# A fused attention and mixture-of-experts layer: eight of sixteen shared-expert tiles moved ahead of the routed ones

## What was changed

- The 16 shared tiles are cut in two. Tiles 0 to 7 run first, ahead of the routed ones (EARLY = 8); tiles 8 to 15 run last.
- The pieces of the last half batch, which stood alone, are placed between the chunks of the early tiles by tables for PE, DVE and ACT (PE_AT, DVE_AT, ACT_AT); the routing (route_tiles, route_rows) comes on DVE at early tiles 4 and 6. The x of the first two early tiles is loaded and transposed during the last attention steps.
- The shared weights are split first and stay in SBUF with experts 0 and 1 (HELD = 3). The late experts come back one per early tile.
- An early tile stores h2 + shared into h2_d. Its routed rows are added later: each of the eight late tiles, after its own four adds, makes four more for an early tile whose rows lie in `base` (add_routed), and stores it. Eight loads fill `base` ahead of the late tiles.
- The copy of Gelu's result to its high part (Ghi) moves from DVE to ACT. The combine stage gathers into four buffers instead of two.

```diff
-EARLY = 3
+HELD = 3
+EARLY = 8
+LATE0 = EARLY + RT
+TILES = RT + FT
+PE_AT = {7: [("c_rms", 0), ("c_rms_apply", 0), ("c_turn", 0)], 9: [("c_project", 0)], 11: [("c_turn", 1)],
+         13: [("c_project", 1)], 22: [("c_norm", 0), ("c_norm_apply", 0), ("c_turn2", 0)], 24: [("c_logits", 0)],
+         25: [("c_turn2", 1)], 27: [("c_logits", 1)], 31: [("c_top2", 0), ("c_slots", 0)]}
+DVE_AT = {(0, 0): [("c_rms_apply", 0)], (0, 3): [("c_turn", 0)], (1, 1): [("c_project", 0)], (1, 3): [("c_turn", 1)],
+          (1, 4): [("c_project", 1), ("c_norm", 0)], (2, 3): [("c_norm_apply", 0)],
+          (3, 1): [("c_turn2", 0)], (3, 3): [("c_logits", 0), ("c_turn2", 1)],
+          (3, 4): [("c_logits", 1), ("c_top2", 0)], (4, 3): [("c_slots", 0)]}
...
     @block.sync
+        for p in range(EARLY):
+            if p + 1 < EARLY:
+                load_hb(p + 1, p + 1)
+            if p + 2 < EARLY:
+                sp.wait_ge(fT_ps, p + 1)
+                load_x(p + 2, p + 2)
+            if p + 2 < NE - 1:
+                load_late(p + 2)
+            store_tile(p, h2_d, p)
+            if p == 1:
+                beside(0, BATCH, LAST_HALF, more=False)
+            if p == 4:
+                sp.wait_ge(slots_known, 2 * BATCH)
+                load_late(NE - 1)
+                sp.wait_ge(stored, 32 * 2 * BATCH)
+                sp.dma_start(bpj, bproj.rearrange("(a e) d -> a (e d)", a=1).broadcast_to([P, NE * D])
+                             ).then_inc(bp_in, 16)
+            if p == 5:
+                sp.wait_ge(texp_rdy, 2)
+                sp.wait_ge(scat, 16 * 2 * TT)
+                load_tokens(0, 0)
+                load_tokens(0, 1)
...
+        load_hb(LATE0, LATE0 - RT)
+        sp.wait_ge(f_y, LATE0)
         for s in range(2):
+            sp.wait_ge(yo_out[s], 16 * first_late(s))
+        for n in range(EARLY):
+            sp.dma_start(base[:, n], h2_d[rows_of(n), :].rearrange("(h p) d -> p h d", p=P)).then_inc(base_in, 16)
+        for p in range(LATE0, TILES):
+            if p + 2 < TILES:
+                load_late_x(p + 2)
+            if p + 1 < TILES:
+                load_hb(p + 1, p + 1 - RT)
+            store_tile(p, out_rows, p - RT)
+            n = p - LATE0
+            sp.wait_ge(joined, n + 1)
+            sp.dma_start(out_rows[rows_of(n), :].rearrange("(h p) d -> p h d", p=P), base[:, n]
+                         ).then_inc(joined_out, 16)
...
     @block.gpsimd
+        for c in range(FT):
+            n = c // 2
+            T = EARLY + n if c % 2 == 0 else n
+            if c >= 4:
+                if c % 2 == 0:
+                    pool.wait_ge(f_yo, LATE0 + n - 1)
+                else:
+                    pool.wait_ge(joined, n - 1)
...
     @block.vector
+        def add_routed(t, c, acc, signal, each):
+            T = t - RT if c % 2 == 0 else c // 2
+            dve.wait_ge(yg_in[c % 4], 64 * (c // 4) + 64)
+            for k in range(2):
+                for h in range(2):
+                    ins = dve.scalar_tensor_tensor(acc[:, h, :], yg[:, c % 4, h, k, :],
+                                                   gate[:, k, 2 * T + h:2 * T + h + 1], acc[:, h, :],
+                                                   ALU.mult, ALU.add)
...
+            add_routed(t, 2 * (t - LATE0), yo[:, s], f_yo, comb_passed)
+            if t == LATE0:
+                dve.wait_ge(base_in, 16 * EARLY)
+            add_routed(t, 2 * (t - LATE0) + 1, base[:, t - LATE0], joined, comb_passed)
...
+        for t in range(EARLY):
+            split_gelu(t // 2, t % 2, DVE_AT)
+            if t:
+                finish((t - 1) // 2, (t - 1) % 2, True)
+                beside(0, BATCH, DVE_AT.get((t, 4), ()))
+            if t == 4:
+                route_tiles()
+            if t == 6:
+                route_rows()
+            if t + 2 < EARLY:
+                take_xT((t + 2) // 2, t % 2)
...
     @block.tensor
+        pe.wait_ge(w_step, 3 * 4 * HELD)
+        pe.wait_ge(e_done, NU * BATCH)
+        w_s = slot_of(SHARED) * EW
+        up(0, 0, w_s, pace)
+        for t in range(EARLY):
+            if t + 1 < EARLY:
+                up((t + 1) // 2, (t + 1) % 2, w_s, pace)
+            if t + 2 < EARLY:
+                turn((t + 2) // 2, t % 2, True)
+            if t == 0:
+                pe.wait_ge(y_done, NG * BATCH)
+            down(t // 2, t % 2, w_s, pace)
+            if t == EARLY - 2:
+                pe.wait_ge(taken[6], fills.n[6])
+                turn(EARLY // 2, 0)
+        turn(EARLY // 2, 1)
+        pe.wait_ge(texp_rdy, 2)
+        pe.wait_ge(late_in, 16 * 4 * (NE + 1 - HELD))
+        up(EARLY // 2, 0, weights_of(EARLY // 2, 0, False))
```

More of the change, by code:

```diff
@@ L336, in build @@
     yo_out = [sem("y_stored0"), sem("y_stored1")]
-    yg_in = [sem("routed_rows_landed0"), sem("routed_rows_landed1")]
+    yg_in = [sem(f"routed_rows_landed{u}") for u in range(4)]
+    base_in, joined, joined_out = sem("early_rows_landed"), sem("early_rows_joined"), sem("early_rows_stored")
     hb_in = [sem("h2_landed0"), sem("h2_landed1")]
@@ L470, in _, with load_late, rows_of, load_x @@
         batch(BATCH - 1, after=False)
-        def load_late(e, landed):
+        def load_late(e):
             for q in range(4):
-                dst = wts[:].rearrange("p (n s c) -> p n s c", s=2, c=PART)[:, 2 * e + q // 2, :,
+                dst = wts[:].rearrange("p (n s c) -> p n s c", s=2, c=PART)[:, 2 * slot_of(e) + q // 2, :,
                                                                            (q % 2) * 1024:(q % 2 + 1) * 1024]
[L476 to L487, removed]
+                sp.dma_start(dst, wl_d[slot_of(e) - HELD, q]).then_inc(late_in, 16)
+        out_rows = out.rearrange("b s d -> (b s) d")
+        def rows_of(T):
+            return bass.ds(T * TS, TS)
+        def load_x(p, T):
+            sp.dma_start(X[:, p % 2], fs_d[rows_of(T), :].rearrange("(h p) c -> p h c", p=P)
+                         ).then_inc(Xs_in[p % 2], 16)
+        def load_hb(p, T):
+            sp.dma_start(hb[:, p % 2], h2_d[rows_of(T), :].rearrange("(h p) d -> p h d", p=P)
+                         ).then_inc(hb_in[p % 2], 16)
+        def store_tile(p, dst, T):
+            sp.wait_ge(f_yo, p + 1)
+            sp.dma_start(dst[rows_of(T), :].rearrange("(h p) d -> p h d", p=P), yo[:, p % 2]
+                         ).then_inc(yo_out[p % 2], 16)
         def load_tokens(i, s):
@@ L541, in _, with load_late_x @@
-        out_rows = out.rearrange("b s d -> (b s) d")
+        def load_late_x(p):
+            sp.wait_ge(fT_ps, p - 1)
+            load_x(p, p - RT)
         store_routed(RT // 2 - 1, 0)
-        load_x(RT // 2, 1)
-        load_x(RT // 2 + 1, 0)
+        load_late_x(LATE0)
+        load_late_x(LATE0 + 1)
         store_routed(RT // 2 - 1, 1)
         store_routed(RT // 2, 0)
[L547 to L551, removed]
@@ L558, in _ @@
+        for s in range(2):
+            sp.wait_ge(yo_out[s], 16 * ((TILES + 1 - s) // 2))
+        sp.wait_ge(joined_out, 16 * EARLY)
     @block.gpsimd
@@ L570, in _ @@
         pool.dma_start(slot_d.rearrange("(p t) a -> p (t a)", p=P), zeros).then_inc(slot0, 16)
-        chunks = [(e, q) for e in range(NE + 1) for q in range(4)]
+        chunks = [(e, q) for e in [SHARED] + list(range(NE)) for q in range(4)]
         def load(n):
@@ L626, in gather @@
             t = 2 * i + s
-            if not (isinstance(t, int) and t < 2):
-                pool.wait_ge(fT_ps, t - 1)
+            pool.wait_ge(fT_ps, EARLY + t - 1)
             pool.wait_ge(slot_in[s], 16 * i + 16)
@@ L662, in gather_pair @@
                     pool.indirect_dma_start(
[L663 to L671, removed]
+                        out=yg[:, c % 4, h, k, :], out_offset=None, in_=ys_d,
+                        in_offset=bass.IndirectOffsetOnAxis(ap=idxj[:, c % 4, 2 * h + k:2 * h + k + 1], axis=0)
+                    ).then_inc(yg_in[c % 4], 16)
     @block.scalar
@@ L744, in _, with gelu @@
         batch(BATCH - 1, after=False)
[L745 to L751, removed]
+        def gelu(i, s, shared, between=None):
             t = 2 * i + s
@@ L755, in gelu, with high @@
             else:
-                e = act.value_load(texp[0:1, bass.ds(t, 1)], min_val=0, max_val=NE - 1)
+                e = act.value_load(texp[0:1, bass.ds(t - EARLY, 1)], min_val=0, max_val=NE - 1)
+            def high(v):
+                r = slice(2 * v, 2 * v + 2)
+                act.wait_ge(f_g, UJ * t + v + 1)
+                if v == 0 and not (isinstance(t, int) and t < 2):
+                    act.wait_ge(f_y, t - 1)
+                act.copy(Ghi[:, s, r, :], G32[:, r, :]).then_inc(f_hi, 1)
             for v in range(UJ):
@@ L765, in gelu @@
                 ins.then_inc(f_g, 1)
-        gelu(0, 0, False)
-        gelu(0, 1, False)
-        with act.Fori(1, RT // 2) as i:
+                if v:
+                    high(v - 1)
+            high(UJ - 1)
+            if between is not None:
+                beside(0, BATCH, between)
```

(187 more changed lines are left out.)

180 lines of the change are left out of this document (75 added, 105 removed).

## The computation

```python
h = einsum('bhid,oi,od->bho', x, weighted_sum, weight)      # token mixing, batch 4 x 512 x 256
h = concatenate([h, txt], axis=1)                           # 4 x 1024 tokens of width 256
h = h + attn(layernorm(h))    # 16 heads, 4 kv heads, head_dim 16, causal, rms-normed q and k, rotary,
                              # ternary weights, rms norm ahead of the output projection
h = h + ffn(layernorm(h))

def ffn(x):                                                 # 4096 tokens
    shared = gelu(x @ Wfc_s + bfc_s) @ Wproj_s + bproj_s    # 256 -> 1024 -> 256
    p, i = top_k(softmax(x @ Wr), 2); p = p / sum(p)        # 8 experts, 2 of them per token
    routed = sum over the two of p * (gelu(x @ Wfc[e] + bfc[e]) @ Wproj[e] + bproj[e])
    return shared + routed
```

## The kernel as it stood

| | |
|---|---|
| median of 3 runs | 1490.44 us (1471.94 to 1503.63) |
| span of the profiled execution (the page's time for it) | 1491.8 us |
| PE busy | 1185.8 us (79%) |
| DVE busy | 814.9 us (55%) |
| ACT busy | 634.3 us (43%) |
| POOL busy | 533.9 us (36%) |

### Profiler output for the unedited kernel

One profiled execution on the slowest core, in us unless ns is written; L12 is line 12 of the kernel. 1 busy time (PEld: TensorE's weight loads), 2 busy tenths in 40 slices (PEclk: granted clock), 3 DMA queues, 4 the chain that ended last, 5 costly groups with the idle time before them and its releaser, 6 DMA issues.

```text
span 1491.8 us, 30730 instructions
## 1 busy us (share of the span) xinstructions
PE 1185.8 (79%) x10327; PEld 845.3 (57%) x10328; DVE 814.9 (55%) x1561; ACT 634.3 (43%) x1052; POOL 533.9 (36%) x481
## 2 busy tenths in 40 slices
PE   3418587757698788977697149999999999999997
PEld 3215333335243454334233038999989999899996
DVE  5683756636255472566532415455454544558776
ACT  1207476525477566775674022332323233232331
POOL 7999999862002020011102222222222222034332
PEclk9759898879899799998898569999999999999999
DMA  5225344444000200001003631111111111134342
GB/s 179 71 68 173 113 137 146 142 99 30 1 29 1 73 29 1 30 1 44 1 29 88 223 117 50 51 42 49 49 48 51 46 52 43 43 107 130 109 131 88
DMA packets 64882, 108.64 MB, mean 73 GB/s; under 512 B 14968, under 2 KB 39104, under 8 KB 64672
## 3 DMA queue, kind: packets, MB, share of 16 engines
q1 hardware_dynamic: 46864, 57.30, 13.1%
q0 software_dynamic: 17936, 50.25, 11.2%
HBM read 71.97 MB, written 35.55 MB: 72 GB/s over the span
## 4 chain that ended last, share of the span: by engine, by line
PE 64%; DVE 18%; ACT 6%; issue 5%; DMA 4%; another core or an unknown queue 2%; SPq 1%; POOL 1%; ACTq 0%; DVEq 0%; POOLq 0%
PE ps L1372 19%; PE ps L1387 19%; PE ps L1298 7%; PE ps L1284 6%; ACT wts L734 3%; PE ps L1212 2%; PE ps L1224 2%; PE ps L1351 2%; DMA work<-txt 2%; PE ps L1228 2%; PE ps L1234 1%; PE ps L1249 1%; PE ps L1287 1%; DVE work L852 1%
## 5 line engine op out<-in xcount | busy, mean ns | idle before, releaser
L763 ACT ACTIVATE work<-ps,bfc_t 128x256 f32<-128x256 f32 x440 | 184.3, 470 | 404.2 <-PE ps L1372 404.2
L734 ACT ACTIVATE wts<-ps 128x1024 f32<-128x1024 f32 (+3 forms) x384 | 291.6, 812 | 90.1 <-PE ps L1287 52.1
L1372 PE MATMUL ps<-work,wts 128*128 128x256 f16 x2640 | 298.9, 274 | 0.0
L1387 PE MATMUL ps<-wts,work 128*128 (+1 forms) x2640 | 297.0, 273 | 0.0
L1372 PEld LDWEIGHTS ps<-work,wts 128*128 (+1 forms) x2640 | 259.2, 98 | 31.0 <-issue 0.2
L1387 PEld LDWEIGHTS ps<-wts,work 128*128 128x128 f16 x2640 | 256.1, 98 | 28.7
L1284 PE MATMUL ps<-wts 128*128 128x512 f16 (+3 forms) x768 | 202.8, 351 | 59.6 <-ACT wts L734 47.3
L1284 PEld LDWEIGHTS ps<-wts 128*128 128x128 f16 x768 | 73.2, 103 | 187.1 <-ACT wts L734 139.7
L1298 PE MATMUL ps<-wts 128*32 128x512 f32 (+3 forms) x1536 | 175.8, 529 | 3.8 <-issue 3.8
L1102 DVE COPY work<-ps 128x1024 f16<-128x1024 f16 x55 | 38.0, 692 | 224.0 <-PE ps L1351 188.2
L610 POOL COPY scat_idx<-posi 128x8 int32 x8 | 4.0, 504 | 430.7 <-DVEq L1001 430.7
(11 more groups left out here) (178 smaller groups left out, 1330.0 us busy)
## 6 DMA issues: line engine op xcount, KB each, us to landing
wl_d<-split POOLq DMA_DIRECT2D x48, 256.0 KB, 2.7
wts<-wl_d SPq DMA_DIRECT2D x24, 512.0 KB, 11.2
ys_d<-stage SPq DMA_DIRECT2D x39, 256.0 KB, 2.0
work<-x SPq DMA_DIRECT2D x16, 512.0 KB, 4.9
stage<-L_ffn_Wfc POOLq DMA_DIRECT2D x16, 512.0 KB, 4.6
stage<-L_ffn_Wproj POOLq DMA_DIRECT2D x16, 512.0 KB, 4.7
fs_d<-wts SPq DMA_DIRECT2D x8, 512.0 KB
h_d<-work SPq DMA_DIRECT2D x8, 512.0 KB
```

Of the source, the lines that this page charges most:

```text
L734: act.activation(pbuf[:, u % 4, :, 0:w], ps[:, 2 * (u % 2):2 * (u % 2) + 2, 0:w], ACT.Exp, scale=HD ** -0.5).then_inc(e_done, 1)
L763: ins = act.activation(G32[:, j, :], ps[:, v, a * TS:(a + 1) * TS], ACT.Gelu_apprx_tanh, bias=bfc_t[:, bass.ds(e * FJ + j, 1)], scale=1.0 ...
L1372: ins = pe.matmul(ps[:, v, a * TS:(a + 1) * TS], wts[:, bass.ds(w0 + (wpart * PART + o), P)], XT[:, s, 2 * xpart + c, :], start=n == 0, st ...
L1387: ins = pe.matmul(ps[:, 4 + s, h * D:(h + 1) * D], g[:, s, j, h * P:(h + 1) * P], wts[:, bass.ds(w0 + (2 + wpart) * PART + j * D, D)], sta ...
```

## A guess before measuring

Where the change acts, the kernel was taken as bound by latency, with PE nearly idle for 76.6 us. Sum: 1490 - 79 + 6 + 5 + 25 + 3 = 1450 us; predicted 1452 us, range 1430 to 1480.

## Timing with the edit

Change in run time: +1.4%.

The kernel became slower: 1502.35 us (median of 20 runs) beside 1483.36 us (20 runs of the kernel before), ratio 1.0136, 95% interval 1.0101 to 1.0171. The ratio compares the faster executions of both kernels only, and the profiled execution of the changed kernel is one of its longer ones. It spans 1513.8 us; that of the kernel before spans 1491.8.

A forecast was written before the change was run, and what follows sets the result against it.

The forecast's parts named there:

- Eight tiles into the 77 us gap: Between attention and first routed tile: eight shared tiles fill PE's gap, returning 79 us; pieces cost 6, x waits 5.
- Waits for x behind 2 MB of late weights at 5 us: Early stage: x loads queue behind 2 MB of late weights per tile, costing 5 us in all.
- The late loop (join, load of x, turn): Late tiles: x loads only after the join; nearly 4 us stall for five tiles, 19 us, plus 6 for the first.
- the join lies in this loop: Late tiles: SyncE loads the x of the tile two ahead only after routed rows are added to two tiles.
- The tail "grows by 3 us": End of the kernel: the tail grows by 3 us.
- the routing chain of 46 us: Slot matmuls to first routed tile: starting some 42 us into the early stage, it ends near 895, before the early tiles.
- The forecast's way to a slower kernel: Early and late tiles: DVE's order holds tiles 5 us, weights delay x, gathers stall 8 us; about 1505 us; slower 0.05.

The follow-up runs named there:

- both moves of x: Changed kernel with SyncE's x loads of early and late shared tiles each issued one tile earlier: 1449.5 us, ratio 0.9884 to the kernel before.

## Looking back

### Why the prediction was wrong

The forecast was 1452 us, from 1430 to 1480, against 1490 for the kernel before; the changed kernel took 1502 against 1483. The forecast gave 0.31 to a time within 2% of the kernel before, which is where it came out (1.4% slower), and 0.05 to a slowdown above that. The main cause of the slowdown is the order of loads on SyncE: the x of each shared tile is issued only two tiles ahead, behind a store that must first wait for the tile before (and for its join too, the adds for an early tile, in the late stage). The kernel before issued x three tiles ahead and had no such wait. PE stood idle 27 us for x in the early stage (first early tile's matmuls to the first routed tile's, 131.2 us) and 33 us in the late one (end of the routed tiles' matmuls to the end, 135.3 us), and ran the matmuls after each stall slowly. So the filled gap returned 28 us and the late stage took 45.7 more. With nothing moved but these loads, one tile earlier, the kernel's ratio to the one before went from 1.0136 to 0.9884 (0.9796 to 0.9972). Its 1449.5 us are no late hit for the forecast: the kernel before took 1471.13 us on that chip.

Below, the pieces are the small products that finish the last half batch of the attention; a tile's turn is the transposes of its x on PE, its up and down are its two products of 5.24 us each.

- **Eight tiles into the 77 us gap: the mechanism was right, its yield was not.** The forecast had 79 us returned, less 11. The traces give 28. Of the missing 40, 24 are idle PE (29.4 us of it, 26.7 of them for x, 5 forecast), 8 are the pieces and the slow matmuls (14.4 us where 6 were forecast), 5 lie between the last attention matmul and the first early one, where PE waits for DVE's last copy and transposes its sums, and the last 2 are the slow first matmuls of the routed tiles, which count in the next stage; that one shortened by 0.4 us.
- **"Waits for x behind 2 MB of late weights at 5 us": this step failed, 26.7 us measured.** It counted the time of the data and not SyncE's order. The load for a tile stands behind the store of an earlier one, which waits for DVE's result; that leaves it 5.24 us, one up, until PE asks. At tile 7 it also stood behind the last expert's weights and the biases' broadcast, whose issue alone took SyncE 6.3 us: 16.6 us of idle PE. With the x loads a tile earlier all of these waits went and the stage fell from 131.2 to 114.1 us.
- **The late loop (join, load of x, turn) was foreseen and sized too small: 25 us forecast, 45.7 measured.** The waits themselves are 33.4 us: the first one, behind the loads of early rows, 10.1 (6 forecast), the other five 4.7 each (nearly 4; the forecast's own terms, 5.6 + 3.1 - 5.24, give 3.5). Measured, the terms are 5.5 us on DVE, 0.4 to issue the joined store and 4.1 for the load to land, where 3.1 were forecast. The other 12.3 us are a term that the sum lacked: after each stall PE is in part at the lower clock. A down then takes 6.5 to 7.7 us instead of 5.24 and a turn 0.6 to 1.04 instead of 0.45; the granted clock of the stage is 0.74 to 0.91 where the routed tiles have 1.00. The Trainium skill, "TensorE: Matmul & The Clock Gate", Part 1, says the low clock is the default and activity releases it, with 1.2 and 2.4 GHz as its two levels. The traces agree: with x early, and no stall above 2 us, the granted clock is 1.00 and the same matmuls average 273 ns instead of 309.
- **That the join lies in this loop was right.** With its adds left out, and all loads in their places, the late stage shortened by 15.2 us.
- **The tail "grows by 3 us" was wrong: 8.3 us both times.** The last tile's four more adds are there (2.0 us), but in the kernel before DVE first waited 1.8 us after PE's end for the last tile's h2 rows (the attention's result, to which it adds), and in the changed one it starts after 0.2.
- **That the routing chain of 46 us ends before the early tiles was nearly true in the changed kernel (PE waits 1.0 us there), but only because those were late.** The slot matmuls, the last on PE before the tokens are sorted to experts, came 56 us into the stage and not 42. With x early PE waits 8 to 15 us for the first routed rows: from the slot matmuls to the first routed tile's turn it takes 53.7 us and took 44.9 before. With the slot matmuls at the same time in both traces, SyncE comes to the token loads 8 us later than before, behind the last expert's weights and the biases, and a load of 1 KB lands in 10 us where it took 1.9; the gathers behind it win 7 of these 16 us back.
- **The forecast's way to a slower kernel had half of it.** It blamed DVE's mixed order, the weights and the gathers together. Its 1505 us lie near the measured 1502, but by luck: two of its three terms were not there. DVE's order shows no wait above 2 us once the early tiles run. The doubled gathers are a floor of the late stage (6 us per four gathers, sixteen sets, 96 us in a stage that took 89.6 in the kernel before), but in the changed kernel they hid behind the longer loop. With the loop gone, 20 us of them came to light: without the gathers and adds for the early tiles, which leaves their routed part out of the output, the stage took 88.2 us instead of 108.1, and the ratio fell to 0.9734.

In one account: set on the profile of the kernel before, 1491.8 us, the forecast's sum gives 1451.8; the profile of the changed kernel has 1513.8, 62.0 more. Of these 4.8 are the attention's, 39.9 the early stage's and 20.7 the late one's; 3 go off for the tail that did not grow, and 0.4 for the routed tiles.

### What to carry to other kernels

When work is moved into a gap, follow its loads on the queue that issues them, in program order: a load behind a store that waits for a result is late by that wait, whatever the bandwidth. Count from "when can it be issued" to "when is it asked for", issue it as soon as its buffer is free, and compare how many tiles ahead the old loop issued it (here three, and two after the change). A stall of PE is to be priced with the slow matmuls behind it, here a third on top of the waits (12.3 on 33.4 us); and look for what the old loop hid, since work squeezed from sixteen tiles into eight needs its engine (here GpSimd) to have twice the room.

### What the runs showed of the hardware that was not expected

- Issuing a DMA from SyncE, 0.4 to 0.6 us in most rows, took 6.32 us for the 1 MB broadcast of the biases in the changed kernel. With both moves of x it took 5.48 us, and the plain load of 256 KB right behind it 6.14. The traces show no wait of SyncE in front of either. What holds the issue was not tested.
- A 1 KB load of token numbers landed in 1.7 to 2.1 us in the kernel before. In the three kernels with the early x moved, where it followed the weights and the broadcast, the slowest took 9.8, 9.9 and 10.8 us.
- In the run with both moves PE stood 4.9 us in the middle of an early tile's up with no releaser in the trace, while these loads were outstanding. Its cause stays open.
- An indirect gather of 128 rows costs GpSimd 0.94 to 0.98 us in most rows (mean 1.01) and 0.3 us until the next, and a set of four 0.76 us more behind the copy of its indices: 6 us per set.
